# Key and query stacks seven partitions apart instead of six, in a cross-attention kernel

**Profiler page.** How to read it: one execution, slowest core, us unless ns; L and a number is a source line. 1 busy time by engine, 2 the same in 40 slices (tenths; PEclk the granted TensorE clock), 3 DMA queues, 4 the chain that set the end, 5 groups by cost and what they waited for, 6 DMA issues and landing times.

```text
span 621.4 us, 17966 instructions
## 1 busy us (share of the span) xinstructions
PE 527.2 (85%) x7077; PEld 374.5 (60%) x7077; DVE 329.6 (53%) x737; ACT 290.3 (47%) x570; POOL 174.3 (28%) x240
## 2 busy tenths in 40 slices
PE   2966898999799899979999988999983666599996
PEld 1654576676567666757676666766662335266664
DVE  2664682675278278437737834764755735132221
ACT  2421656575375666637567563755662211032221
POOL 2223332523143262224234323333700101401111
PEclk9968999999799999979999997999986665599999
DMA  8769858746854975784498488047705600668881
GB/s 236 151 201 242 206 170 211 187 135 166 207 129 142 221 177 159 170 210 119 133 226 194 153 200 198 4 143 203 153 3 166 175 0 1 218 204 287 286 290 52
DMA packets 67491, 104.48 MB, mean 168 GB/s; under 512 B 7616, under 2 KB 46257, under 8 KB 67424
## 3 DMA queue, kind: packets, MB, share of 16 engines
q1 hardware_dynamic: 53312, 88.79, 53.4%
q10 hardware_dynamic: 13296, 13.12, 7.5%
q0 software_dynamic: 816, 1.58, 0.7%
HBM read 77.86 MB, written 25.59 MB: 166 GB/s over the span
## 4 chain that ended last, share of the span: by engine, by line
PE 67%; DVE 11%; DMA 6%; issue 6%; ACT 4%; SPq 3%; POOL 1%; DVEq 0%; ACTq 0%; POOLq 0%
PE bank L1310 12%; PE bank L1400 9%; PE bank L1381 8%; PE bank L1350 7%; PE bank L1323 7%; PE bank L730 5%; PE bank L749 4%; PE bank L1286 4%; PE bank L1326 3%; DVE mx L1517 2%; ACT prob L1212 2%; SPq L1061 2%; DMA x_sb<-in_x 2%; DMA k_parts<-kp 2%; DVE res L1504 1%
## 5 line engine op out<-in xcount | busy, mean ns | idle before, releaser
L1517 DVE TENSOR_REDUCE mx<-bank 128x1 f32<-128x512 f32 x192 | 122.0, 684 | 30.7 <-PE bank L1350 30.1
L1212 ACT ACTIVATE prob<-bank 128x512 f32<-128x512 f32 (+1 forms) x208 | 113.8, 595 | 42.7 <-PE bank L1381 40.7
L1113 POOL TENSOR_TENSOR kp<-res,kp 128x512 bf16<-128x512 f32 x64 | 59.4, 928 | 158.8 <-DVE kp L1511 157.6
L1133 POOL TENSOR_TENSOR vaug<-res 128x256 f32<-128x256 f32 (+1 forms) x104 | 74.7, 729 | 97.8 <-ACT res L1221 97.5
L1310 PE MATMUL bank<-cxT_part,wk_part 128*128 128x512 f32 (+1 forms) x384 | 94.4, 384 | 3.0 <-DVE res L1504 3.0
L1221 ACT ACTIVATE res<-bank 128x512 f32<-128x512 f32 (+1 forms) x104 | 62.2, 598 | 67.7 <-PE bank L1326 56.3
L1323 PE MATMUL bank<-wkv_parts,cxT_part 128*128 128x512 f32 (+1 forms) x208 | 87.5, 449 | 2.2 <-DVE qtok L1573 2.0
L1381 PE MATMUL bank<-qst,kst 99*128 99x64 bf16 (+1 forms) x1664 | 72.3, 195 | 11.3 <-ACT prob L1212 5.9
L1400 PE MATMUL bank<-prob,vaug 128*17 128x64 f32 (+1 forms) x3328 | 72.2, 227 | 11.4 <-issue 10.8
L1381 PEld LDWEIGHTS bank<-qst,kst 99*128 99x128 bf16 (+1 forms) x1664 | 59.4, 100 | 25.1 <-ACT prob L1212 9.7
L1310 PEld LDWEIGHTS bank<-cxT_part,wk_part 128*128 128x128 f32 x384 | 63.9, 193 | 15.8 <-DVE res L1504 3.4
(11 more groups left out here) (183 smaller groups left out, 505.7 us busy)
## 6 DMA issues: line engine op xcount, KB each, us to landing
kst<-k_parts SPq DMA_DIRECT2D x192, 200.1 KB, 5.2
w_sb<-in_L_ffn_W SPq DMA_DIRECT2D x18, 1024.0 KB, 5.9
cx<-in_ctx ACTq DMA_DIRECT2D x24, 512.0 KB, 4.4
k_parts<-kp SPq DMA_DIRECT2D x48, 256.0 KB, 4.6
k_parts<-kp SPq DMA_DIRECT2D x48, 144.2 KB, 5.0
qst<-q_parts SPq DMA_DIRECT2D x6, 256.0 KB, 5.1
a_slots<-empty SPq DMA_DIRECT2D x1, 1419.0 KB, 12.5
x_slots<-empty SPq DMA_DIRECT2D x1, 1408.0 KB, 6.1
```

Of the source, the lines that this page charges most:

```text
L1113: pool.tensor_tensor(kp[2][:, g, c * CH * P:c * CH * P + w], res[:, k % RR, 0:w], kp[1][:, g, c * CH * P:c * CH * P + w], ALU.subtract).th ...
L1133: pool.tensor_tensor(vaug[0:r, t, :, 0:DH], res[0:r, t % RR, 0:D].rearrange("p (h d) -> p h d", d=DH), res[0:r, t % RR, D:2 * D].rearrange ...
L1212: act.activation(prob[0:rows_, n % RP, :], bkS[n % 2][0:rows_, :], ACT.Exp).then_inc(s_exp, 1)
L1517: dve.tensor_reduce(mx[:, g * NPJ + j, c:c + 1], bkX(n)[:, :], AX.X, ALU.max).then_inc(s_mx, 1)
```

**Starting point.**

- times of three runs: 610.51, 619.02 and 624.0 us, median 619.02 us
- the profiled execution: 623.23 us, span 621.4 us
- PE, PEld busy: 527.2 us (85%), 374.5 us (60%)
- DVE, ACT, POOL busy: 329.6, 290.3 and 174.3 us
- granted TensorE clock, mean: 0.913
- share of the chain that ended last: PE 67%, DVE 11%, DMA 6%, issue 6%
- stack transfers, kst: x192, 200.1 KB, 5.2 us median to landing

**Computes.**

```python
# x (8, 64, 256), ctx_1024 (8, 1601, 256), float32
def _L0_xattn_ref(Q, K, Wq, bq, Wk, bk, Wv, bv, Wo, bo, g0, b0, g1, b1):
    H = 16
    Qp = Q @ Wq + bq
    Kp = K @ Wk + bk
    Vp = Kp @ Wv + bv
    # Qh, Kh, Vh: heads of dh = 16
    scores = jnp.einsum('bhqd,bhkd->bhqk', Qh, Kh) / math.sqrt(dh)
    attn = jax.nn.softmax(scores, axis=-1)
    Oh = Qh + jnp.einsum('bhqk,bhkd->bhqd', attn, Vh)
    ...

x = x + _L0_xattn_ref(_layernorm(x), ctx_1024, ...)
x = x + _L0_attn_ref(_layernorm(x), ...)
x = x + _L0_ffn_ref(_layernorm(x), ...)
```

**Change tried.** Dimension d and slot now stand on partition 3 + 7 d + slot, and the stacks have 114 rows. The three rows of the maximum are on partitions 0 to 2. One row between two dimensions (the seventh) is unused; `kst` and `qst` are filled with zeros once at the start, `kst` in two halves by VectorE and GpSimd, `qst` by ScalarE. `kst` gets an even number of columns. Both score products take all 114 rows; in the first, rows 0 to 2 of `qb` hold zeros. The transfer that spreads the ones to all heads is issued later from SyncE's queue, and TensorE waits for it ahead of the first "b".

```diff
--- before.py
+++ after.py
@@ -47,8 +47,10 @@
     NV = KT
     NTR = KD * NC
     NKP = 2 * NC
-    QR = 6 * DH
-    KR = QR + 3
+    GAP = 7
+    ROW = 3
+    KR = ROW + GAP * (DH - 1) + 6
+    assert KR <= P
     VW = DH + 1
     CUT = NC // 2 * CH * P
     RP = 4
@@ -167,9 +169,9 @@
         cxT = [ab(f"cxT_part{n}", [P, KD, SK + SK % 2], F32R) for n in range(2)]
         kp = [ab(f"kp{n}", [P, KD, SK], BF16) for n in range(3)]
         res = ab("res", [P, RR, CH * P])
-        kst = ab("kst", [KR, H, SK], BF16)
+        kst = ab("kst", [KR, H, SK + SK % 2], BF16)
         qst = ab("qst", [KR, H, T], BF16)
-        qb = ab("qb", [QR, H, SQ], BF16)
+        qb = ab("qb", [KR, H, SQ], BF16)
 
         setup = ExitStack()
 
@@ -233,6 +235,8 @@
         s_const = sem("s_const")
         s_ones = sem("s_ones")
         s_kones = sem("s_kones")
+        s_kzero = sem("s_kzero")
+        s_qzero = sem("s_qzero")
         l_kones = sem("l_kones")
         l_x = sem("l_x")
         l_wk = sem("l_wk")
@@ -1023,9 +1027,6 @@
             sp.dma_start(bqc[:, :], bq.rearrange("(k p) -> p k", p=P), allow_slow_non_contiguous=True).then_inc(l_w, 16)
 
 
-            sp.wait_ge(s_kones, 1)
-            sp.dma_start(kst[QR:KR, 1:H, :], kst[QR:KR, 0:1, :].broadcast_to([KR - QR, H - 1, SK])
-                         ).then_inc(l_kones, 16)
             for n, vec in enumerate((bq, bv, bo, g0, b0, g1, b1)):
                 sp.dma_start(rows[:, n, :], vec.rearrange("(a n) -> a n", a=1).broadcast_to([P, D])
                              ).then_inc(l_rows, 16)
@@ -1058,18 +1059,23 @@
                     sp.wait_ge(s_pv, i * UB - (1 - g) * UG)
                 for a in range(2):
                     for slot, part in enumerate((0, 0, 0, 1, 1, 2)):
-                        sp.dma_start(kst[slot:QR:6, g * HG + a * 4:g * HG + a * 4 + 4, :],
+                        sp.dma_start(kst[ROW + slot:KR:GAP, g * HG + a * 4:g * HG + a * 4 + 4, 0:SK],
                                      k_scr[part, g * P + a * 64:g * P + a * 64 + 64, :].rearrange("(h d) n -> d h n", d=DH)
                                      ).then_inc(l_kst[2 * g + a], 16)
 
 
+            sp.wait_ge(s_kzero, 2)
+            sp.wait_ge(s_kones, 1)
+            sp.dma_start(kst[0:ROW, 1:H, 0:SK], kst[0:ROW, 0:1, 0:SK].broadcast_to([ROW, H - 1, SK])
+                         ).then_inc(l_kones, 16)
             sp.wait_ge(s_qparts, 1)
             for n in range(3):
                 sp.dma_start(q_scr[n].rearrange("(k p) t -> p k t", p=P), qp[n][:, :, :]).then_inc(l_qw, 16)
             write_keys(0, 0, True)
             sp.wait_ge(l_qw, 48)
+            sp.wait_ge(s_qzero, 1)
             for slot, part in enumerate((0, 1, 2, 0, 1, 0)):
-                sp.dma_start(qst[slot:QR:6, :, :],
+                sp.dma_start(qst[ROW + slot:KR:GAP, :, :],
                              q_scr[part].rearrange("(h d) t -> d h t", d=DH)).then_inc(l_qst, 16)
             stack_keys(0, 0, True)
             write_keys(0, 1, True)
@@ -1092,7 +1098,9 @@
                 pool.affine_select(out=m[:, :], in_=m[:, :], compare_op=ALU.not_equal, fill=1.0, base=0,
                                    pattern=[[-1, P]], channel_multiplier=1).then_inc(s_const, 1)
             pool.wait_ge(s_const, 4)
-            pool.memset(kst[QR:KR, 0, :], 1.0).then_inc(s_kones, 1)
+            pool.memset(kst[:, HG:H, :].rearrange("p h n -> p (h n)").bitcast(F32), 0.0).then_inc(s_kzero, 1)
+            pool.wait_ge(s_kzero, 2)
+            pool.memset(kst[0:ROW, 0, :], 1.0).then_inc(s_kones, 1)
             pool.wait_ge(s_kones, 1)
             pool.wait_ge(s_half, 1)
             pool_pow(pool, 1, range(NT))
@@ -1100,7 +1108,7 @@
             pool.wait_ge(s_pow, 1)
 
             def batch_queries(i):
-                pool.tensor_copy(qb[:, :, :], qst[0:QR, :, bass.ds(i * SQ, SQ)]).then_inc(s_qb, 1)
+                pool.tensor_copy(qb[:, :, :], qst[:, :, bass.ds(i * SQ, SQ)]).then_inc(s_qb, 1)
 
             def third_parts(b, units, first):
                 for k in units:
@@ -1199,7 +1207,7 @@
                     elif kind == "m":
 
                         act.wait_ge(s_mtr, 2 * i + n + 1)
-                        act.activation(qst[QR:KR, n * HG:(n + 1) * HG, bass.ds(i * SQ, SQ)],
+                        act.activation(qst[0:ROW, n * HG:(n + 1) * HG, bass.ds(i * SQ, SQ)],
                                        bank[0][:, 0:HG * SQ // 2].bitcast(BF16)[0:3, :]
                                        .rearrange("p (h q) -> p h q", q=SQ), ACT.Copy).then_inc(s_mrow, 1)
                     elif kind == "s":
@@ -1224,6 +1232,10 @@
                         act.wait_ge(s_pv, i * UB)
                         act.activation(osb[:, :], bkO[:, 0:H // 4 * SQ], ACT.Copy).then_inc(s_ocp, 1)
 
+            act.wait_ge(s_const, 3)
+            act.activation(qst[:, :, :].rearrange("p h t -> p (h t)").bitcast(F32).rearrange("p (a b) -> p a b", b=P),
+                           ident[0:KR, :].unsqueeze(1).broadcast_to([KR, H * T // 2 // P, P]), ACT.Copy, scale=0.0
+                           ).then_inc(s_qzero, 1)
             act.wait_ge(l_wk, 32)
             act.activation(wk2[0][:, :, :], wk_sb[:, :, :], ACT.Copy).then_inc(s_wk1, 1)
             body(0, True, FIRST_ORDER, True)
@@ -1331,6 +1343,8 @@
                         if u == 0:
                             pe.wait_ge(l_kst[2 * g], i * 96 + 96)
                             pe.wait_ge(s_qb, i + 1)
+                            if first:
+                                pe.wait_ge(l_kones, 16)
                         if u == FC * NPJ // 2:
                             pe.wait_ge(l_kst[2 * g + 1], i * 96 + 96)
                         if n >= UG:
@@ -1349,7 +1363,7 @@
                                 h = g * HG + 2 * j + e
                                 mm = pe.matmul(bkX(n)[64 * e:64 * e + SQ, at:at + w],
                                                qb[:, h, :],
-                                               kst[0:QR, h, key:key + w], start=True, stop=True)
+                                               kst[:, h, key:key + w], start=True, stop=True)
                         mm.then_inc(s_ms, 1)
                     elif kind == "m":
                         pe.wait_ge(s_mp, 2 * i + n + 1)
@@ -1379,8 +1393,8 @@
                                 h = g * HG + 2 * j + e
                                 at = place * P + e * SQ
                                 mm = pe.matmul(bkS[n % 2][0:keys(t), at:at + SQ],
-                                               kst[0:KR, h, t * P:t * P + keys(t)],
-                                               qst[0:KR, h, bass.ds(b * SQ, SQ)],
+                                               kst[:, h, t * P:t * P + keys(t)],
+                                               qst[:, h, bass.ds(b * SQ, SQ)],
                                                start=True, stop=True)
                         mm.then_inc(s_st, 1)
                     elif kind == "a":
@@ -1462,6 +1476,7 @@
 
         @block.vector
         def _(dve):
+            dve.memset(kst[:, 0:HG, :].rearrange("p h n -> p (h n)").bitcast(F32), 0.0).then_inc(s_kzero, 1)
             dve.memset(bkO[:, :], 0.0).then_inc(s_oz, 1)
             if SK % 2:
```

**Outcome.** Faster: a run takes 2.6% less time than it did.

The changed kernel took 602.88 us (median of four runs, 597.32 to 604.16) against 621.51 us (610.51 to 624.43) for the kernel before on the same chip: a ratio of 0.9743, 95% interval 0.9689 to 0.9797. That is faster by 2.6%. The profiled execution took 604.06 us, with a span of 602.3 us against 621.4.

A forecast was written before the change was run, and what follows sets the result against it. It took TensorE, almost always busy between 70 and 460 us, as the bound. Fills of 0.5 us less 2.9 us of first-batch waits and 1.0 us of unexplained waits gave near -3 us of 619: 616 us, between 606 and 623.

The forecast's parts named there:

- the spread of the partitions: Stack transfers: spreading their sixteen rows over partitions more evenly can make them land sooner.
- a tenth sooner: Stack transfers: if they land a tenth sooner, most of TensorE's 2.9 us of first-batch waits go, and the 1.8 us too.
- seven of eight batches would not feel quicker transfers: Batches: for seven of the eight, a stack transfer already lands before it is needed.
- took 1 us off for them: TensorE, 70 to 460 us: perhaps 1 us of the 10.8 us of unexplained waits follows, as an estimate.
- the one row that it had read: TensorE, 70 to 460 us: the row with 10.8 us of waits for nothing the profile shows.
- the 1.8 us of direct wait: TensorE, 70 to 460 us: its only wait for a stack transfer, 1.8 us, expected to go with quicker transfers.
- The way to the other side: TensorE's unexplained waits are late instructions held up by stack transfers; most of 10.8 us goes, 606 us; over 2% faster: 0.12.
- 114 rows as free: Matmuls: tiles growing from 96 or 99 rows to 114 cost nothing, since a matmul streams the column count.
- The fills at the start: Kernel start: one-time zero fills, at most 5.0 us on ScalarE and about 6.0 on VectorE, cost about 0.5 us.

**Why the prediction was wrong.**

The main cause of the measured gain is this: with rows seven partitions apart the stack transfers land in 4.1 us instead of 5.2, and TensorE, whose instructions come late while such transfers fill the DMA engines (share 1.04 in the window of the 3.40 us stop), stops less and runs less at the low clock behind these stops (0.50 behind that one). In the profiled executions its waits for nothing that the profile shows, between 70 and 460 us, fell from 14.7 us (10.8, 3.0 and 0.9 on three lines) to 5.7. The changed kernel took 602.88 us against 621.51, ratio 0.9743 (0.9689 to 0.9797).

- **The cause of the quicker transfers, right, but only one of two candidates until run.** The forecast gave the spread of the partitions as the reason that a transfer might land sooner. With stride six and the new even row length alone the kernel took the time of before (0.9979, 0.9938 to 1.0021); with stride seven and the old odd length it kept the gain (0.9657, 0.9571 to 0.9742); with sixteen neighbouring partitions it took 13.5% longer and a transfer 10.7 us. The size was misjudged: "a tenth sooner" was a fifth (5.2 to 4.1 us). The first used partition moved from 0 to 3 together with the stride; the two were not separated.
- **That seven of eight batches would not feel quicker transfers, wrong: the step that failed.** The forecast looked for the transfers' price in the rows where TensorE waits for the stack, 1.8 us after the first batch. That price was real and small: over the whole span those waits fell from 4.6 to 0.6 us. The larger price stood in the rows in which TensorE waits for nothing that the profile shows. The forecast left them unexplained and took 1 us off for them; they fell by 9.0 us, 6.0 of these on the value products, the one row that it had read. Its sum also left out the 1.8 us of direct wait that it said would go. With the stack transfers of batches 2 to 8 cut to 128 of 1601 columns, at stride six (the other keys stay those of the first batch), these stops fell to 0.3 us and the kernel took 598.42 us (0.9614, 0.9546 to 0.9682). Whether a transfer lands before it is needed was the wrong question; what else travels on the same engines was the right one.
- **The clock, missing from the sum.** A stop can cost more than its length. After the 3.40 us stop at 158.88 us the granted clock was 0.50 for the next six microseconds, and a product that takes 0.40 us at a granted clock of 1.00 took 0.63. Behind the changed kernel's 1.37 us stop at 358.09 us there was no slow stretch: the granted clock was 1.00 from 360 to 366 us, and from 360.69 us on the same product took 0.40 us. In four stretches of 90 us from 70 us on the mean clock was 0.98, 0.96, 0.96 and 0.96 before, and 0.98, 1.00, 0.98 and 1.00 in the changed kernel; by these rows, as an estimate, 9.0 us less of full-clock time was lost. With 9.0 us of stops and 4.0 us of direct waits that makes 22 us, against 19.1 us of span. About 2 us of it went to the later start told below; an exact division was not measured.
- **The way to the other side, named and then underweighted.** The forecast did name late instructions held up by the stack transfers, with 606 us as the time and a chance of 0.12 for over 2%. That mechanism is what happened. The time came out lower still although 4.8 of the 10.8 us stayed, since the forecast priced the stops without the slow microseconds behind them.
- **114 rows as free, right.** The forecast took the taller tiles to cost nothing. The score products have the same medians with 114 rows as with 99 and 96: 193 and 381 ns. Its ground, that the columns count, holds for these products: on 96 and on 114 rows alike, those with 512 columns took 392 ns in the mean and those with 65 columns 197 ns, though not in proportion to the columns.
- **The fills at the start, low.** Put at 0.5 us, they made the query parts 1.73 us late and the first stack transfer 2.17 us (47.10 us against 44.93). The fills themselves were shorter than estimated (5.40 us on VectorE, 3.62 on ScalarE), but TensorE began at 9.79 us instead of 8.63, and the eight transposes from 19.28 us took 1.97 us where they had taken 1.09. The quicker transfers made it good: the first score product started at 56.86 us against 56.84.

That the late thing is the instructions themselves can be read in the traces. The instruction queue q8 moved 55 packets of 16 KB, 0.90 MB; over TensorE's 7077 matmuls and 7077 loads that is about 64 bytes for each, so a packet holds some 256 instructions, an estimate from these counts. The six longest of these stops before the change, 14.4 of the 14.7 us, lie 7, 6, 7, 13 and 7 times 256 instructions of TensorE apart, without one instruction over (matmuls, loads and the semaphore instructions of its queue counted), and each ended 1.4 to 1.6 us after such a packet had landed. At the place of the 3.40 us stop, the packet landed 1.6 us after TensorE had begun the 256 instructions ahead of it with the small transfers, 4.1 us after with stride seven, 5.6 with stride six and 8.3 with sixteen neighbours; the stops there were 0, 1.82, 3.40 and 4.79 us. The packets and the distances between the stops agree on blocks of 256 instructions; the stops came to 14.7 us before the change and to 5.7 us after it.

Why seven partitions are better than six was shown as an effect of place, not as a mechanism. The forecast's reason, rows spread over the partitions more evenly, was its author's estimate: the runs show 5.2, 4.1 and 10.7 us to landing for stride six, stride seven and sixteen neighbours, and not what it is about the place that counts. Why a step of one partition more is worth 1.1 us stays open.

**What to carry to other kernels.**

A wait of TensorE for nothing that the profile shows, in the middle of identical products and while the DMA share is near 1 (1.04 and 0.94 here), can be its own instructions arriving late: in this long program without a loop, heavy transfers cost there even though their data mostly landed in time (about 24 us at stride six, by the run with small ones). Count TensorE's instructions from one such stop to the next; here the count was a multiple of 256 each time. Price a change to transfers by those rows too, and add the stretch at the lower clock behind the longer stops (six microseconds at 0.50 behind one of 3.40 us). Where a transfer writes a few strided partitions, try another spacing: the same packets and bytes took 4.1, 5.2 or 10.7 us to land here by nothing but the partitions they went to.

**What the runs showed of the hardware that was not expected.**

Sixteen neighbouring partitions were the worst target of the three, with 66.3% of the DMA engines' time over a longer span for the 88.79 MB that take 48.9% with stride seven. A stop of 3.40 us was followed by six microseconds with a granted clock of 0.50, so that it cost more behind itself than one would read from the list of waits; behind one of 1.37 us there was no slow stretch. The instruction packets came later the longer the stack transfers took (2.2, 4.1, 5.2 and 10.7 us to landing): at one and the same place of TensorE's program one landed 1.6, 4.1, 5.6 or 8.3 us after TensorE had begun the 256 instructions ahead of it.
